# Fillers on a constant tile, and a new order of the preparation in a fused attention and feed-forward kernel

**Profiler page.** The page is one execution under the profiler, slowest core; times in us unless marked ns, Lnnn a source line. Parts: engine busy times, 40 slices in busy tenths (PEclk is TensorE's granted clock), DMA queues, the critical chain, the costliest instruction groups (busy, mean ns, idle before and its releaser), DMA issues.

```text
span 413.4 us, 7204 instructions
## 1 busy us (share of the span) xinstructions
PE 405.5 (98%) x2539; PEld 247.4 (60%) x2539; DVE 289.5 (70%) x681; ACT 207.6 (50%) x340; POOL 68.2 (16%) x103
## 2 busy tenths in 40 slices
PE   7899999999999999999999999999999999999997
PEld 4677888854458445664457545574456644574446
DVE  5688996979875888658965798747895684644222
ACT  3798479258622792248812595226922576123110
POOL 2683321300130020300221020300203001000000
PEclk9999999999999999999999999999999999999999
DMA  7320632131224504063035313054042130041001
GB/s 217 106 74 17 167 124 55 51 102 52 56 48 128 153 0 101 17 120 143 0 101 127 102 51 101 1 127 152 0 101 65 25 140 2 0 105 51 0 2 51
DMA packets 47019, 31.36 MB, mean 76 GB/s; under 512 B 30608, under 2 KB 45080, under 8 KB 47000
## 3 DMA queue, kind: packets, MB, share of 16 engines
q1 hardware_dynamic: 46832, 30.98, 27.0%
q10 hardware_dynamic: 168, 0.14, 0.1%
HBM read 16.39 MB, written 4.24 MB: 50 GB/s over the span
## 4 chain that ended last, share of the span: by engine, by line
PE 93%; DVE 2%; POOL 2%; issue 1%; DMA 1%; ACT 0%; DVEq 0%; POOLq 0%
PE fbank L1707 58%; PE fbank L1731 12%; PE fbank L1639 7%; PE mbank L1679 6%; PE mbank L1573 4%; PE fbank L1662 2%; PE fbank L1595 1%; PE fbank L1573 1%; PE mbank L1607 1%; DMA x_in<-L_attn_x_dram 1%; POOL w L491 1%; PE fbank L1752 1%; DVE xn L930 1%; POOL xn L463 0%; PE fbank L1747 0%
## 5 line engine op out<-in xcount | busy, mean ns | idle before, releaser
L1707 PE MATMUL fbank<-r,w 128*128 128x512 f16 x896 | 196.5, 379 | 0.0
L1707 PEld LDWEIGHTS fbank<-r,w 128*128 128x128 f16 x896 | 87.7, 98 | 103.2
L737 ACT ACTIVATE r<-fbank 128x512 f16<-128x512 f32 x112 | 66.4, 594 | 114.1 <-PE fbank L1707 114.1
L1216 DVE SCALAR_TENSOR_TENSOR r<-fbank,r 128x512 f16<-128x512 f32 x112 | 76.7, 689 | 51.8 <-ACT r L737 51.8
L1731 PE MATMUL fbank<-w,r 128*128 128x256 f16 x448 | 52.6, 273 | 0.1
L1707 PE MATMUL fbank<-h_t,w 128*128 128x512 f16 x224 | 49.5, 379 | 0.0
L1731 PEld LDWEIGHTS fbank<-w,r 128*128 128x128 f16 x448 | 43.3, 98 | 8.1 <-DVE r L1216 1.7
L695 ACT ACTIVATE square<-coords_wide,pos_neg 128x128 f32<-128x128 f32 (+3 forms) x56 | 36.5, 728 | 6.0 <-DMA coords_wide<-coords_dram 6.0
L499 POOL TENSOR_TENSOR dist<-dist,causal 128x128 f32<-128x128 f32 x28 | 11.9, 457 | 163.7 <-ACT dist L701 163.7
L1707 PEld LDWEIGHTS fbank<-h_t,w 128*128 128x128 f16 x224 | 21.8, 98 | 25.1 <-DVE h_t L1172 0.2
L1639 PE MATMUL fbank<-r,w 128*128 128x256 f16 x256 | 29.5, 273 | 0.1
(11 more groups left out here) (163 smaller groups left out, 433.5 us busy)
## 6 DMA issues: line engine op xcount, KB each, us to landing
coords_wide<-coords_dram SPq DMA_DIRECT2D x7, 768.0 KB, 5.1
x_keep<-L_attn_x_dram SPq DMA_DIRECT2D x8, 512.0 KB, 3.7
x_cur<-x_new SPq DMA_DIRECT2D x8, 512.0 KB, 2.9
out_dram<-y SPq DMA_DIRECT2D x15, 256.0 KB, 2.6
x_in<-L_attn_x_dram SPq DMA_DIRECT2D x7, 512.0 KB, 4.1
k_bits<-L_ffn_k_dram SPq DMA_DIRECT2D x3, 512.0 KB, 7.6
wo_rows<-L_attn_wo_dram SPq DMA_DIRECT2D x1, 256.0 KB, 3.1
wv_rows<-L_attn_wv_dram SPq DMA_DIRECT2D x1, 256.0 KB, 4.2
```

Of the source, the lines that this page charges most:

```text
L737: nc.scalar.activation(r[:, 0, use % NF, :], fbank[use % FBANKS][:, :], ACT.Relu)\
L1216: nc.vector.scalar_tensor_tensor(out=r[:, 1, use % NF, :], in0=fbank[use % FBANKS][:, :], scalar=0.0, in1=r[:, 0, use % NF, :], op0=ALU.ma ...
L1707: last = nc.tensor.matmul(fbank[use % FBANKS][:, :], weights[:, k, m * P:(m + 1) * P], moving, start=(k == 0 and part == 0), stop=(k == k_ ...
```

**Old kernel.**

| what | before |
|---|---|
| median time of three runs (lowest to highest) | 413.54 us (413.38 to 414.83) |
| profiled execution: its time, its span | 415.19 us, 413.4 us |
| TensorE matmuls busy | 405.5 us, 98% of the span |
| VectorE, ScalarE, GpSimd busy | 289.5, 207.6, 68.2 us |
| share of TensorE in the chain that ended last | 93% |
| TensorE busy from 0 to 2 us, 16 to 20 us, 25 to 30 us | 0.00, 2.46, 4.22 us |

**Reference program.**

```python
n1 = layernorm(x)
pos = n1 @ w3d.T + b3d                       # 3 coordinates for each token
scores = -dist(pos, pos) / 4                 # causal, the same for all 16 heads
x = x + (softmax(scores) @ (n1 @ wv.T + bv)) @ wo.T + bo
h = concat([n2, -n2])  where n2 = layernorm(x)
h = 2 * relu(s0 * (h @ (+-1 of k0)))
h = 2 * relu(s1 * (h @ (+-1 of k1)))
out = x + s2 * (h @ (+-1 of k2))
```

**Change tried.** The filler matmuls at the start read a constant tile that VectorE fills, instead of the identity that GpSimd makes, and are split around the bound of w3d. The second token tile is loaded by SyncE's queue instead of ScalarE's. On VectorE the average and variance of the late two token tiles, and the scale of the value weights, stand ahead of the sums of squares; the second high part of `wvo` moves from ScalarE to VectorE. The signs of the layers' scales and their four factors move from VectorE to GpSimd, which now also waits for the first probabilities before it adds the bias to x, and makes `w1` tile 4 after the second normalization instead of before it. ScalarE's late squares are reordered.

```diff
+            sp.dma_start(x_in[:, 1:HT, :], tokens(x, 0)[:, 1:HT, :]).then_inc(tile_loaded[1], 16)
...
-            act.dma_start(x_in[:, 1:HT, :], tokens(x, 0)[:, 1:HT, :]).then_inc(tile_loaded[1], 16)
...
             rstd1_of_half(1)
             normalize1_late()
+            pool.wait_ge(small_made, 2)
+            nc.gpsimd.tensor_scalar(signs[:, :], scales[:, 0:2], 0.0, 2.0, ALU.is_ge, ALU.mult).then_inc(signs_made, 1)
...
+            nc.gpsimd.tensor_scalar(w_factors[:, 3:4], signs[:, 0:1], -2.0 * W0_SCALE, None, ALU.mult)\
+                .then_inc(factors_made, 1)
             pool.wait_ge(keep_loaded, 16)
             pool.wait_ge(v_bias_made, 1)
+            pool.wait_ge(probs_done, 1)
             first_bias(0)
             w0_tile(1)
             w1_tile(2)
-            w1_tile(4)
             rstd2_of_half(0)
             pool.wait_ge(xn2_done, HT)
+            w1_tile(4)
             w1_tile(5)
             w1_tile(0)
             w1_tile(6)
...
             wvo_hi(0)
-            wvo_hi(1)
             first_distance(0)
...
-            first_squares(1, 0)
             v_hi(0, 2, late_v_banks)
             v_hi(0, 3, late_v_banks)
-            first_squares(1, 1, slice(0, HT))
+            first_squares(1, 0, slice(0, HT))
             first_h_hi(0)
-            first_squares(1, 1, slice(HT, NT))
+            first_squares(1, 0, slice(HT, NT))
+            first_squares(1, 1)
...
+            nc.vector.memset(warm[:, :], 1.0).then_inc(warm_made, 1)
...
             ln1_stats(0, range(HT, NT))
+            first_ln1_average(2)
+            first_ln1_average(3)
+            first_ln1_var(1)
+            bound_of(0)
+            power_down(0)
+            power_up(0)
+            power_scales(0)
             first_sum_zx()
-            bound_of(0)
-            first_ln1_average(2)
-            power_down(0)
-            first_ln1_average(3)
-            power_up(0)
-            first_ln1_var(1)
-            power_scales(0)
             first_sum_zxy()
             wvo_lo(0)
+            wvo_hi(1)
             wvo_lo(1)
...
-            pe.wait_ge(ident_made, 2)
-            keep_warm(fbank[0], 5)
+            pe.wait_ge(warm_made, 1)
+            keep_warm(fbank[0], 3)
             pe.wait_ge(ones_made, 1)
             pe.wait_ge(largest_found, 1)
             sum_bounds(coord_bank[2], largest_w3d[:, :], ND * COORDS)
+            keep_warm(fbank[0], 3)
...
-            wvo_part(0, 0)
             pe.wait_ge(largest_found, 4)
             sum_bounds(mbank[0], largest_product[:, :], P)
+            wvo_part(0, 0)
             wvo_part(0, 1)
...
             late_turn_xn1()
-            keep_warm(coord_bank[0], 5)
+            keep_warm(coord_bank[0], 2)
             pe.wait_ge(probs_done, 1)
```

More of the change, by code:

```diff
@@ L107, in block_kernel @@
         ident = sb("ident", [P, P], F32)
-        identb = sb("identb", [P, P], BF16)
+        warm = sb("warm", [P, SEQ], BF16)
         causal = sb("causal", [P, P], F32)
@@ L202, in block_kernel @@
         ident_made = sem("ident_made")
+        warm_made = sem("warm_made")
         causal_made = sem("causal_made")
@@ L531, in _ @@
                                     pattern=[[-1, P]], channel_multiplier=1).then_inc(ident_made, 1)
-            pool.wait_ge(ident_made, 1)
-            nc.gpsimd.tensor_copy(identb[:, :], ident[:, :]).then_inc(ident_made, 1)
             pool.wait_ge(filled, 4)
@@ L543, in _ @@
             normalize1_late()
+            pool.wait_ge(small_made, 2)
+            nc.gpsimd.tensor_scalar(signs[:, :], scales[:, 0:2], 0.0, 2.0, ALU.is_ge, ALU.mult).then_inc(signs_made, 1)
+            pool.wait_ge(signs_made, 1)
+            nc.gpsimd.tensor_scalar(signs[:, :], signs[:, :], -1.0, None, ALU.add).then_inc(signs_made, 1)
+            pool.wait_ge(signs_made, 2)
+            nc.gpsimd.tensor_scalar(w_factors[:, 0:1], signs[:, 0:1], 2.0 * W0_SCALE, None, ALU.mult)\
+                .then_inc(factors_made, 1)
+            nc.gpsimd.tensor_scalar(w_factors[:, 1:2], signs[:, 1:2], 2.0 * W1_SCALE, None, ALU.mult)\
+                .then_inc(factors_made, 1)
+            nc.gpsimd.tensor_scalar(w_factors[:, 2:3], signs[:, 1:2], -W1_SCALE, None, ALU.mult)\
+                .then_inc(factors_made, 1)
+            nc.gpsimd.tensor_scalar(w_factors[:, 3:4], signs[:, 0:1], -2.0 * W0_SCALE, None, ALU.mult)\
+                .then_inc(factors_made, 1)
             pool.wait_ge(keep_loaded, 16)
             pool.wait_ge(v_bias_made, 1)
+            pool.wait_ge(probs_done, 1)
             first_bias(0)
@@ L1279, in power_scales, with wvo_hi @@
                                         ALU.mult).then_inc(powers_known, 1)
+            def wvo_hi(c):
+                dve.wait_ge(wvo_summed, c + 1)
+                dve.wait_ge(powers_known, 4)
+                nc.vector.tensor_scalar(wvo[:, 0, c, 0:D], fbank[1 + c][:, 0:D], factors[:, 0, 0:1], None, ALU.mult)\
+                    .then_inc(weights_hi_made, 1)
             def wvo_lo(c):
@@ L1293, in _ @@
             nc.vector.memset(v[:, 0, :, D:D + 1], 1.0).then_inc(bank_free, FBANKS)
+            dve.wait_ge(w3d_loaded, 16)
+            nc.vector.tensor_reduce(largest_w3d[:, :], small_rows[0:ND * COORDS, :], AX_X, ALU.max,
+                                    apply_absolute_value=True).then_inc(largest_found, 1)
             for t in range(HT):
@@ L1299, in _ @@
             first_ln1_var(0)
-            dve.wait_ge(w3d_loaded, 16)
-            nc.vector.tensor_reduce(largest_w3d[:, :], small_rows[0:ND * COORDS, :], AX_X, ALU.max,
-                                    apply_absolute_value=True).then_inc(largest_found, 1)
+            bound_of(1)
+            power_down(1)
+            power_up(1)
+            power_scales(1)
             normalize1_early()
@@ L1305, in _ @@
             dve.wait_ge(small_turned, 1)
[L1306 to L1310, removed]
+            nc.vector.tensor_copy(small_cols[:, 0:SMALL], mbank[1][:, 0:SMALL]).then_inc(small_made, 1)
             dve.wait_ge(powers_known, 2)
@@ L1326, in _ @@
             first_xn1_lo()
[L1327 to L1330, removed]
             first_pos_neg(0)
-            dve.wait_ge(signs_made, 1)
-            nc.vector.tensor_scalar(signs[:, :], signs[:, :], -1.0, None, ALU.add).then_inc(signs_made, 1)
             dve.wait_ge(wo_t_made, ND)
@@ L1341, in _ @@
             ln1_stats(0, range(HT, NT))
-            first_sum_zx()
-            bound_of(0)
-            first_ln1_average(2)
-            power_down(0)
-            first_ln1_average(3)
-            power_up(0)
-            first_ln1_var(1)
-            power_scales(0)
+            first_ln1_average(2)
[5 more added lines that the diff above has]
+            power_scales(0)
+            first_sum_zx()
             first_sum_zxy()
             wvo_lo(0)
+            wvo_hi(1)
             wvo_lo(1)
+            dve.wait_ge(small_turned, 2)
+            nc.vector.tensor_copy(small_cols[:, SMALL:], mbank[1][:, 0:COORDS + 3]).then_inc(small_made, 1)
             dve.wait_ge(wvo_summed, ND + 1)
@@ L1355, in _ @@
             nc.vector.tensor_tensor(v_bias[:, :], fbank[0][:, D:2 * D], bo_wide[:, :], ALU.add).then_inc(v_bias_made, 1)
[L1356 to L1364, removed]
             code_w0()
@@ L1742, in keep_warm @@
             def keep_warm(bank, times):
-                wide = identb[:, :].rearrange("p (a n) -> p a n", a=1).to_broadcast([P, SEQ // P, P])
                 for _ in range(times):
-                    nc.tensor.matmul(bank[:, :].rearrange("p (a n) -> p a n", n=P), identb[:, :], wide,
-                                     start=True, stop=True)
+                    nc.tensor.matmul(bank[:, :], warm[:, 0:P], warm[:, :], start=True, stop=True)
             def wvo_part(c, j):
@@ L1762, in _ @@
             sum_bounds(coord_bank[2], largest_w3d[:, :], ND * COORDS)
+            keep_warm(fbank[0], 3)
+            pe.wait_ge(ident_made, 1)
             pe.wait_ge(w3d_loaded, 16)
             pe.wait_ge(bv_loaded, 16)
-            nc.tensor.transpose(coord_bank[2][:, P:P + ND * (COORDS + 1)], small_rows[:, :],
+            nc.tensor.transpose(mbank[1][:, 0:ND * (COORDS + 1)], small_rows[:, :],
                                 ident[0:ND * (COORDS + 1), 0:ND * (COORDS + 1)]).then_inc(small_turned, 1)
@@ L1769, in _ @@
             first_turn_xn1()
+            pe.wait_ge(small_made, 1)
             pe.wait_ge(wo_loaded, 16)
@@ L1776, in _ @@
                 last.then_inc(wo_turned, 1)
-            pe.wait_ge(rows_loaded, 4 * 16)
-            nc.tensor.matmul(fbank[2][:, D:D + COORDS + 3], ones[0:1, :], constant_row[:, :], start=True, stop=True)\
-                .then_inc(small_turned, 1)
             pe.wait_ge(w3d_made, 2)
@@ L1785, in _ @@
             pe.wait_ge(wv_loaded, 16)
-            wvo_part(0, 0)
             pe.wait_ge(largest_found, 4)
             sum_bounds(mbank[0], largest_product[:, :], P)
+            wvo_part(0, 0)
             wvo_part(0, 1)
-            pe.wait_ge(small_made, 2)
```

(4 more changed lines are left out.)

**Forecast.** TensorE hardly waits from about 28 us; before that the late token tiles bound the start of the layers. 413.5 - 1.9 (gained ahead) + 0.9 (w1 wait) - 0.3 (later transfers, squares) = 412.2 us, between 410.9 and 413.5 us.

**Effect.** The edit hardly moved the run time (-0.36%).

The changed kernel took 413.23 us (median of 22 runs, 412.60 to 415.16), the kernel before, beside it, 414.83 us (22 runs, 413.17 to 415.75). The ratio is 0.9964, 95% interval 0.9953 to 0.9975: 1.5 us faster (0.0036 of 414.83).

What follows compares the result with a forecast made beforehand.

Steps and rivals of the forecast that it cites:

- the order's term: Before the layers: averages straight behind their statistics bring the late tiles' variance 2.4 us sooner, the first probabilities about 1.5 us.
- The rate: Before 9 us: fillers starting earlier bring TensorE's higher rate, squares end up to 2 us sooner, about 0.7 us more; less sure.
- The starting time: The kernel before was taken at 413.5 us, from which the forecast's gains and losses were counted.
- The wait for w1: At the second layer: four w1 tiles behind the second normalization make it wait about 1 us, 0.9 us of the gain lost.
- The last term: Later transfers and squares that come in better order: 0.3 us gained.
- what is gained ahead of the layers: From about 28 us TensorE hardly waits, so an earlier start of the layers, 1.9 us, should come off the end unchanged.

**Why the prediction was right, and where its sum was not.**

It forecast 412.2 us, 1.3 us under the 413.54 us then known; measured were 413.23 us and a ratio that makes 1.5 us. The direction and the size of the gain hold, the terms in it less so, and that they came out at the right sum is partly luck: it had the first layer 1.9 us earlier and 0.6 us of that lost again, and in the profiled pair the first layer started 3.6 us earlier and 1.3 us were lost.

Two things have to be known for what follows. TensorE's matmuls run at a low rate at first and at twice that rate later, and the moment of this rise differs between executions of one kernel: 18 early matmuls, which spread the first coordinates, take 2.1 to 2.4 us where the rise comes early and 3.7 to 4.0 us where it comes late. And the change has three parts: the new start (eight filler matmuls before 6 us that read the constant tile, the second token tile on SyncE's queue, the bound of w3d worked out sooner), VectorE's order, and the remaining moves, those of GpSimd and ScalarE above all.

**The main cause** is the one it put first, VectorE's order: with the late tiles' variance and the scale of the value weights ahead of the sums of squares, the variance came at 11.1 us instead of 14.3, and with the old order alone put back into the changed kernel 1.1 of the 1.5 us were gone (ratio 0.9991 against 0.9964; spans of 412.3 against 411.1 us in two executions that both had an early rise). Without its eight fillers the changed kernel kept the gain (0.9957), and the kernel before with only the new start and the order had it too (0.9963). That is what the order is worth in the company of the other parts: put alone into the kernel before, it made 0.9975, and the new start alone made 0.996. The whole start was not taken out of the changed kernel.

**Where the gain lies.** The times of the kernel before fall into two groups; of its 22 runs beside the change, 7 lay at 413.2 to 414.1 us and 15 from 414.4 us up. The changed kernel's median of 413.23 us is 0.3 us under the median of the lower group and 2.0 us under that of the upper one (413.54 and 415.27 us). So nearly all of the gain is against the upper group. That the longer executions are those with a late rise is shown, by two traces of each, for two kernels with the new start; for the kernel before it is an inference, as its only trace had a late one and the longer time.

**The size of the order's term** was too small. It expected the variance 2.4 us sooner and the first layer 1.5 us sooner by the order, 2.2 us with the rate. Between two executions in which the early matmuls ran at the same lower rate (the kernel before, and the changed kernel without its fillers, 4.00 and 3.75 us for the 18 matmuls), the variance was begun 3.3 us sooner (14.31 and 11.03), the attention 2.1 us (20.67 and 18.58), the first layer 2.7 us (27.83 and 25.16). Part of that is the other engines' new order around the first attention, which the prediction counted too low: with only start and order, and a late rise, the first layer still began at 26.66 us. In that trace the second high part of the value weights still stood on ScalarE ahead of the distances, and VectorE's low part of the probabilities took 1.08 us against 0.56 us in the changed kernel. Why it did is open: it ran beside GpSimd's bias there, but beside the same bias it took 0.56 us in two other traces.

**The rate** it counted as a less sure 0.7 us. In the changed kernel that fits: its span is 411.1 us with the rate up early and 411.7 us without the fillers. But the fillers bring nothing that the median shows (0.9957 without them, 0.9964 with them), and in kernels without the remaining moves the moment of the rise is worth 2 us: the kernel with only the new start and the order took 412.12 us when the 18 matmuls ran in 2.12 us and 414.21 us when they ran in 3.92. The new start, put alone into the kernel before, brought its 0.996 since 8 of its 11 runs lay in the lower of two groups of times (412.7 to 413.1 us, the rate early in the trace from it), against 26 of 96 of the kernel before in its own lower group. So the start makes an early rise likelier and the changed kernel as a whole makes a late one cheap, and in the medians the gains of start and order don't add (0.996 and 0.9975 alone, 0.9963 together). Between executions that both had an early rise the order still adds 0.7 us to the start (spans of 411.0 and 410.3 us).

**The starting time**: 413.54 us was the median of three runs, two of which lay in the kernel before's lower group; over 22 runs its median is 414.83. The absolute time came out 1 us above the forecast for that reason.

**The wait for w1** was forecast at about 1 us, and TensorE waited 1.11 us for the tiles at the second layer. That it costs 0.9 us at the end, as the sum has it, is not borne out: in the changed kernel the chain that ended last goes round that wait, over ScalarE's squares and VectorE's sums, to the low part of the probabilities, for which TensorE waits another 0.2 us at 37.7 us. By this trace the second half's attention could hardly have started sooner without the wait for w1. With the first of the four tiles moved to VectorE the wait stayed at 1.1 us, now for VectorE, and the time with it; no run takes the wait away alone. Beside the kernel that has only start and order, in executions that both had the rate early, the changed kernel starts its first layer 0.42 us sooner, its second 0.82 us later, its second half's attention 0.31 us later, and ends 0.8 us later; so all the other moves together cost that much there, and where the rate rises late they bring about 0.5 us (411.7 against 412.2 us, both without fillers). Which of them costs it was not tried one by one.

**The last term failed**: it added 0.3 us for later transfers and squares in better order, and the prediction let what is gained ahead of the layers come off the end unchanged. In the profiled pair about 0.55 us was gained between the second layer (2.32 us sooner) and the second half's attention (2.87 us sooner), and 0.6 us was lost behind that: 2.3 us reached the end, so the term came to nothing. About 0.25 us went at 50.7 to 54.5 us into the second batch's coordinates, whose load landed 6.8 us after its issue (6.2 us in the kernel before) and put VectorE's squares on the path. The rest went at 80.6 us, where TensorE waits 0.29 us for VectorE's normalized tokens. The seven traces of kernels without the remaining moves show no wait of TensorE behind 42 us.

**What to carry to other kernels.**

Where the times of a kernel fall into groups, look in the traces for the operation that differs before comparing medians, and compare traces of the same group: here one pair of profiles would have credited the fillers with 2 us that they bring only to some executions, and of which the finished kernel's median shows nothing. A gain ahead of a join (here four engines' work before the second layer) reaches the end only as far as the slowest of them moved, so read from the trace when each is done, not only the one that is late now. A part is weighed by taking it out of the finished kernel as well as by adding it to the old one; where two parts cure the same delay, the answers differ.

**What the runs showed of the hardware.**

Kernels with the same eight fillers issued at the same times (from 1.45, 3.35 and 4.95 us) saw TensorE's matmuls double their speed at quite different moments: for the last fillers already, in the changed kernel with VectorE's old order put back; at about 8 us in the changed kernel; only after 12 us in one execution of the kernel that has just the new start. The spreading matmuls took 118 ns for 256 columns (2.13/18 us) or 222 ns (4.00/18 us), which goes with the 2.4 and the 1.2 GHz level; the granted clock that the profile prints was 1.00 in both, so the level is read here from the durations. The Trainium skill's page "TensorE: Matmul & The Clock Gate" (What's actually happening) says that the moment depends on where the first matmul falls in a window that doesn't start anew with the kernel, which makes it vary by half a microsecond either way, and warns not to fit to a count of slow matmuls. That the moment varies between executions of one kernel these traces show; its cause they don't. It varies more here: in the kernel with only the new start and the order, the matmuls speed up at about 7 us in one execution and about 12 us in the other, and the measurement decides.

One of GpSimd's tiny operations on two columns took 0.24 us when VectorE was idle, and 1.13 us beside VectorE's w0 code. The changed kernel's timeline:

```profile
14.78 0.24 POOL L545 TENSOR_SCALAR signs<-small_cols 128x2 f32<-128x2 f32 x1
...
14.92 1.22 DVE L1256 SCALAR_TENSOR_TENSOR w_code<-k_bits 128x1024 uint16<-128x1024 uint16 x1
15.11 1.13 POOL L547 TENSOR_SCALAR signs<-signs 128x2 f32<-128x2 f32 x1
...
16.27 0.56 DVE L1072 SCALAR_TENSOR_TENSOR probs_lo<-probs,probs_hi 128x384 f16<-128x384 f32 x1
...
16.31 0.61 POOL L549 TENSOR_SCALAR w_factors<-signs 128x1 f32<-128x1 f32 x1
```

The operation at 15.11 us ends at 16.24, just after VectorE's at 16.14. With the old order it fell into a pause of VectorE (16.79 to 18.52 us; GpSimd's timeline there):

```profile
17.12 0.24 POOL L545 TENSOR_SCALAR signs<-small_cols 128x2 f32<-128x2 f32 x1
17.44 0.24 POOL L547 TENSOR_SCALAR signs<-signs 128x2 f32<-128x2 f32 x1
```

So the six small operations, four of which followed each other by 0.06 us on VectorE, took GpSimd 2.6 us in the changed kernel (14.78 to 17.42) and 1.4 us in that pause (17.12 to 18.50). VectorE's w0 code took 1.21 to 1.22 us in both. The Trainium skill's "GPSIMD Engine Reference" (Key points) says that GpSimd shares its SBUF interfaces with VectorE and that they contend when VectorE's operation has two SBUF inputs or runs in a mode that uses two ports; w0's code and the probabilities' low part both have two SBUF inputs, and the rows fit that.
